# q bias seeded into PSUM by ScalarE, output bias added to the residual, and the work behind the q products in another order

### Which function is being tuned?

```python
def layer(x, emb, mask, H):          # x: 512 x 512 per core, emb: 1024
    xn = layernorm(x) * w + b
    q = softmax(xn @ Wq + bq, over the columns of a head)
    k = softmax(xn @ Wk + bk, over the tokens, masked)
    v = (xn @ Wv + bv) * valid
    att = k^T v                      # per head
    y = q @ att                      # per head
    scale, shift = split(silu(emb) @ W_emb + b_emb)
    h = layernorm(y) * (1 + scale) + shift
    return x + silu(h) @ W_out + b_out
```

### What was edited?

The bias matmuls, their selector and their split rows are gone. The host hands over each q and output bias repeated on 128 partitions (1 MB for the four), loaded in two halves. ScalarE copies the q bias into the PSUM bank before each q product (`seed_q`), whose matmuls then add onto it. VectorE adds the output bias to the residual rows ahead of the attention sums (`bias_residual`). The film shift has a turn bank of its own, and it and q tile 2 are turned before the last four matmuls of q product 3. VectorE makes the film scale early and adds the shift later (`add_film_shift`), divides y 1 right after it has normalised y 0, and divides y 2 before it normalises y 1. y 0 is turned ahead of q 3, and y 1 after two matmuls of output product 0 where it was four. GpSimd makes the last low part of the layer 0 output weights only when y 0 is normalised.

```diff
...
@@ -104,9 +103,7 @@
 
 
         params = sb("params", [P, LAYERS, PARAMS])
-        bias_rows = sb("bias_rows", [P, DIM])
-        bias_split = sb("bias_split", [P, DIM], F32R)
-        bias_selector = sb("bias_selector", [P, len(BIASED), P], F32R)
+        bias_spread = sb("bias_spread", [P, len(BIASED), DIM])
         bias_v = sb("bias_v", [P, BIAS_V_COLS])
...
@@ -316,11 +313,10 @@
                 weights = of_layer(0, NAMES[0][K]).rearrange("(c p) n -> p c n", p=P)
                 sp.dma_start(raw[:, 0, c, :], weights[:, c, :]).then_inc(first_k_loaded[c], 16)
 
-            def load_biases():
-                sp.dma_start(bias_v[:, :], a["bias_v"]).then_inc(bias_v_loaded, 16)
-                sp.wait_ge(bias_rows_zero, 1)
-                for row in (0, BIAS_LOW_ROW):
-                    sp.dma_start(bias_rows[row:row + len(BIASED), :], a["biases"]).then_inc(bias_rows_loaded, 16)
+            def load_biases(layer):
+                n = LAYERS * layer
+                sp.dma_start(bias_spread[:, n:n + 2, :].rearrange("p n d -> p (n d)"),
+                             a["biases"][:, n * DIM:(n + 2) * DIM]).then_inc(bias_loaded[layer], 16)
 
...
@@ -337,7 +333,11 @@
             for n in range(1, len(RAW_ORDER)):
                 load_raw(n)
                 if RAW_ORDER[n] == ("weights", 0, Q):
-                    load_biases()
+                    sp.dma_start(bias_v[:, :], a["bias_v"]).then_inc(bias_v_loaded, 16)
+                if RAW_ORDER[n] == ("film", 0, 3):
+                    load_biases(0)
+                if RAW_ORDER[n] == ("weights", 1, V):
+                    load_biases(1)
             stores = 0
             for t in range(TILES):
...
@@ -364,12 +363,6 @@
                     for c in range(CHUNKS):
                         if between and n * CHUNKS + c in between:
                             between[n * CHUNKS + c]()
-                        if bias_first and n == 0 and c == 0:
-                            pe.matmul(bank[:, columns], bias_selector[:, BIASED.index((m, layer)), :],
-                                      alternating(bias_split[:, :])[:, columns.start // 2:columns.stop // 2, :],
-                                      start=True, stop=False)
-                            if m == O and t:
-                                pe.wait_ge(g_high_ready, (TILES - 1) * layer + t)
                         if n == 0 and first_high:
                             pe.wait_ge(first_high[0], first_high[1] + c + 1)
                         if t == 0 and lhs is turned_high:
@@ -381,8 +374,8 @@
                                 pe.wait_ge(w_low_ready[m], low_count(m, layer, c))
                         pairs = alternating(rhs[m][:, c, :])[:, columns.start // 2:columns.stop // 2, :]
                         mm = pe.matmul(bank[:, columns], lhs[:, t, c, :], pairs,
-                                       start=(not bias_first and c == 0 and n == 0),
-                                       stop=(c == CHUNKS - 1 and n == 2))
+                                       start=(m != Q and c == 0 and n == 0),
+                                       stop=(c == CHUNKS - 1 and n == 2), skip_group_check=(m == Q))
                 return mm
 
             def turn(bank, tile, t, done):
@@ -414,6 +407,8 @@
                     pe.wait_ge(qT_ready, nth(layer, t - 2))
                 elif t == 0:
                     pe.wait_ge(film_added, 2 * layer + 1)
+                if t == TILES - 1:
+                    pe.wait_ge(film_added, 2 * layer + 2)
                 turn(t % 2, q, t, qT_psum)
 
             def turn_y(layer, t):
...
@@ -465,16 +460,13 @@
                 product(w_bank(V, t), V, layer, t, None, between).then_inc(v_psum, 1)
 
             def project_q(layer, t, between=None):
-                if t == 0:
-                    pe.wait_ge(bias_selector_ready, 1)
-                    pe.wait_ge(bias_split_step, 2)
-                w_bank_free(layer, Q, t)
+                pe.wait_ge(q_seeded, nth(layer, t))
                 product(w_bank(Q, t), Q, layer, t, None, between=between).then_inc(q_psum, 1)
 
             def project_out(layer, t, between=None):
                 w_bank_free(layer, O, t)
-                if t == 0:
-                    pe.wait_ge(film_added, 2 * (layer + 1))
+                if t:
+                    pe.wait_ge(g_high_ready, (TILES - 1) * layer + t)
                 for columns, bank in out_pieces(layer, t):
                     if columns.start:
                         pe.wait_ge(y_ready, nth(layer, t))
@@ -532,7 +524,7 @@
 
             def turn_film_shift(layer):
 
-                w_bank_free(layer, O, 0)
+                pe.wait_ge(qT_ready, nth(layer, 1))
                 pe.wait_ge(film_weighted, EMB_CHUNKS * (layer + 1))
                 for c in range(CHUNKS):
                     mm = pe.transpose(film_shift_psum[:, c, :], film_shift_rows[:, c * P:(c + 1) * P], ident[:, :])
@@ -589,15 +581,13 @@
                 project_q(layer, 2)
                 attend(layer, 0)
                 turn_q(layer, 1)
-                project_q(layer, 3)
+                project_q(layer, 3, {LATE: lambda: (turn_film_shift(layer), turn_q(layer, 2))})
                 attend(layer, 1)
-                turn_q(layer, 2)
-                turn_film_shift(layer)
                 attend(layer, 2)
+                turn_y(layer, 0)
                 turn_q(layer, 3)
-                turn_y(layer, 0)
                 attend(layer, 3)
-                project_out(layer, 0, {MIDDLE: lambda: turn_y(layer, 1)})
+                project_out(layer, 0, {EARLY: lambda: turn_y(layer, 1)})
                 project_out(layer, 1, {MIDDLE: lambda: turn_y(layer, 2)})
                 turn_y(layer, 3)
                 project_out(layer, 2)
...
@@ -791,20 +781,13 @@
                 dve.wait_ge(film_turned, layer + 1)
                 groups = film_scale_psum.rearrange("p c (a b) -> p c b a", a=CHUNKS)[:, :, 0, :]
                 dve.tensor_reduce(film_sums[:, 0, :], groups, AX_X, ALU.add).then_inc(film_added, 1)
-
-            def make_film(layer):
-
...
@@ -812,9 +795,15 @@
                 dve.wait_ge(film_step, steps + 2)
                 dve.scalar_tensor_tensor(out=scale, in0=scale, scalar=1.0, in1=param(FILM_SCALE),
                                          op0=ALU.add, op1=ALU.mult).then_inc(film_step, 1)
+                dve.tensor_tensor(shift_, shift_, param(FILM_EMB_BIAS + CHUNKS), ALU.add).then_inc(film_step, 1)
+
+            def add_film_shift(layer):
+                shift_ = film_shift[:, layer, :]
+                dve.wait_ge(film_summed, layer + 1)
+                dve.tensor_reduce(film_sums[:, 1, :], film_shift_psum, AX_X, ALU.add).then_inc(film_added, 1)
+                dve.wait_ge(film_added, 2 * layer + 2)
+                dve.wait_ge(film_step, FILM_STEPS * layer + 4)
                 dve.tensor_tensor(shift_, shift_, film_sums[:, 1, :], ALU.add).then_inc(film_step, 1)
-                dve.wait_ge(film_step, steps + 4)
-                dve.tensor_tensor(shift_, shift_, param(FILM_EMB_BIAS + CHUNKS), ALU.add).then_inc(film_step, 1)
 
             def divide_y(layer, t):
 
@@ -854,7 +843,14 @@
                 dve.tensor_tensor(turned_low[:, 0, :, :], turned[:, 0, :, :], turned_high[:, 0, :, :], ALU.subtract)\
                    .then_inc(g_low_ready[0], 1)
 
+            def bias_residual(layer, t):
+                if t == 0:
+                    dve.wait_ge(bias_loaded[layer], 16)
+                dve.tensor_tensor(x_rows[:, t, :], x_rows[:, t, :], bias_spread[:, BIASED.index((O, layer)), :],
+                                  ALU.add).then_inc(res_biased, 1)
+
             def add_out(layer, t):
+                dve.wait_ge(res_biased, nth(layer, t))
                 for n, (columns, bank) in enumerate(out_pieces(layer, t)):
                     dve.wait_ge(o_psum, nth(layer, t) + n)
                     dve.tensor_tensor(x_rows[:, t, columns], x_rows[:, t, columns], bank[:, columns], ALU.add)\
@@ -909,7 +905,12 @@
                     raise_k_max(layer, 3)
                 make_k_shift(layer)
                 weight_film(layer, range(EMB_CHUNKS - 2))
-                copy_film(layer)
+                if layer == 0:
+                    copy_film(layer)
+                for t in range(TILES):
+                    bias_residual(layer, t)
+                if layer:
+                    copy_film(layer)
                 sum_attention(layer)
                 take_q(layer, 0)
                 add_film(layer)
@@ -919,15 +920,15 @@
                 take_q(layer, 2)
                 divide_y(layer, 0)
                 y_moments_of(layer, 0)
+                add_film_shift(layer)
                 take_q(layer, 3)
                 normalise_y(layer, 0)
-                make_film(layer)
                 divide_y(layer, 1)
                 y_moments_of(layer, 1)
+                divide_y(layer, 2)
+                normalise_y(layer, 1)
                 high_of_first_gated(layer)
```

(55 more changed lines are left out.)

### What does the profiler show before the change?

One profiled execution on the slowest core, in us unless ns is written; L12 is line 12 of the kernel. 1 busy time (PEld: TensorE's weight loads), 2 busy tenths in 40 slices (PEclk: granted clock), 3 DMA queues, 4 the chain that ended last, 5 costly groups with the idle time before them and its releaser, 6 DMA issues.

```text
span 141.0 us, 2378 instructions; the slowest of 8 cores (138.9 to 141.0 us)
## 1 busy us (share of the span) xinstructions
PE 131.3 (93%) x882; PEld 108.4 (77%) x882; DVE 99.1 (70%) x206; ACT 75.3 (53%) x152; POOL 68.4 (49%) x86
## 2 busy tenths in 40 slices
PE   7894999999999999969999999999999999799992
PEld 7873778867788789856688888768778899686791
DVE  0289744659959997989879864469239967999431
ACT  4064378953549293666476669707370232955910
POOL 7359257948909999710655232920078001014530
PEclk9999599999999999999999999999999999999999
DMA  3899999988962967149930000018000000000322
GB/s 76 213 209 306 363 331 310 314 176 194 301 263 26 349 232 250 48 149 267 367 114 0 0 0 0 0 23 278 2 5 2 0 0 0 0 0 5 127 90 81
DMA packets 10539, 19.27 MB, mean 137 GB/s; under 512 B 1048, under 2 KB 1432, under 8 KB 10528
## 3 DMA queue, kind: packets, MB, share of 16 engines
q1 hardware_dynamic: 10528, 19.13, 43.4%
HBM read 18.08 MB, written 1.05 MB: 136 GB/s over the span
## 4 chain that ended last, share of the span: by engine, by line
PE 75%; DVE 8%; DMA 6%; ACT 6%; SPq 2%; issue 1%; DVEq 0%
PE psum_w L383 38%; PE psum_k L383 17%; PE psum_t L390 7%; DMA raw_weights<-in_L_cond_Wk 6%; PE psum_k L510 4%; PE psum_t L522 3%; PE psum_k L497 2%; ACT turned L1007 2%; PE psum_w L368 2%; PE psum_k L450 1%; DVE normed L844 1%; DVE q_max L729 1%; DVE q L731 1%; DVE k_max L744 1%; SPq L317 1%
## 5 line engine op out<-in xcount | busy, mean ns | idle before, releaser
L967 ACT ACTIVATE turned<-psum_t,params 128x128 f32<-128x128 f32 x32 | 12.0, 456 | 9.3 <-PE psum_t L390 8.1
L1103 POOL TENSOR_TENSOR y_rstd<-y_var,minus_half 128x1 f32<-128x1 f32 x8 | 4.6, 572 | 25.4 <-DVE y_var L840 25.4
L1007 ACT ACTIVATE turned<-psum_t,film_shift,film_scale 128x128 f32<-128x128 f32 x32 | 12.0, 458 | 8.2 <-PE psum_t L390 8.2
L776 DVE SCALAR_TENSOR_TENSOR film_shift_rows<-raw_weights,emb_cols,film_shift_rows 128x512 f32<-128x512 f32 x14 | 15.6, 1116 | 0.5
L1118 POOL TENSOR_TENSOR w_low_o<-raw_weights,w_high_o 128x512 fp32r<-128x512 f32 x8 | 10.4, 1322 | 10.6 <-ACT w_high_o L955 10.6
L1118 POOL TENSOR_TENSOR w_low_q<-raw_weights,w_high_q 128x512 fp32r<-128x512 f32 x8 | 11.6, 1468 | 7.5 <-ACT w_high_q L955 5.0
L980 ACT ACTIVATE v<-psum_w,v_mask 128x512 f32<-128x512 f32 x8 | 5.5, 688 | 14.9 <-PE psum_w L383 14.9
L383 PE MATMUL psum_k<-w_high_k,turned_high 128*128 128x512 f32 x32 | 10.9, 428 | 2.3 <-ACT w_high_k L955 2.0
L1118 POOL TENSOR_TENSOR w_low_k<-raw_weights,w_high_k 128x512 fp32r<-128x512 f32 x7 | 9.4, 1360 | 5.4 <-ACT w_high_k L955 3.9
L1118 POOL TENSOR_TENSOR w_low_v<-raw_weights,w_high_v 128x512 fp32r<-128x512 f32 x8 | 10.9, 1394 | 2.1 <-ACT w_high_v L955 2.1
L996 ACT ACTIVATE q<-q 128x512 f32<-128x512 f32 x8 | 5.1, 632 | 12.6 <-DVE q L731 12.6
(11 more groups left out here) (135 smaller groups left out, 326.4 us busy)
## 6 DMA issues: line engine op xcount, KB each, us to landing
raw_weights<-in_L_cond_film_emb_W SPq DMA_DIRECT2D x4, 1024.0 KB, 13.6
raw_weights<-in_L_cond_W_emb SPq DMA_DIRECT2D x4, 1024.0 KB, 9.0
raw_weights<-in_L_cond_Wv SPq DMA_DIRECT2D x2, 1024.0 KB, 8.3
raw_weights<-in_L_cond_Wq SPq DMA_DIRECT2D x2, 1024.0 KB, 10.6
x_rows<-in_x SPq DMA_DIRECT2D x4, 256.0 KB, 6.8
raw_weights<-in_L_cond_Wk SPq DMA_DIRECT2D x4, 256.0 KB, 6.3
raw_weights<-in_L_cond_Wk SPq DMA_DIRECT2D x1, 1024.0 KB, 9.0
raw_weights<-in_L_cond_film_out_W SPq DMA_DIRECT2D x1, 1024.0 KB, 6.9
```

The lines of the kernel that those rows point to most:

```text
L776: dve.scalar_tensor_tensor(out=film_shift_rows[:, :], in0=weights, scalar=scale, in1=film_shift_rows[:, :], op0=ALU.mult, op1=ALU.add)\
L967: act.activation(turned[:, t, c, :], first_xT(c) if first else psum_t[:, t % 2, c, :], ACT.Identity, scale=params[:, layer, LN_SCALE + c:L ...
L1007: act.activation(turned[:, t, c, :], psum_t[:, t % 2, c, :], ACT.Silu, scale=film_scale[:, layer, c:c + 1], bias=film_shift[:, layer, c:c ...
```

### How fast was the old version?

| | before |
|---|---|
| time, median of 3 runs | 142.64 us (142.41 to 142.76) |
| profiled execution, its own time | 142.74 us |
| its span on the slowest core | 141.0 us (cores 138.9 to 141.0) |
| TensorE busy | 131.3 us, 93% |
| VectorE busy | 99.1 us, 70% |
| ScalarE busy | 75.3 us, 53% |
| GpSimd busy | 68.4 us, 49% |
| HBM read | 18.08 MB |

### Faster or slower?

The edit cost 3.0% of the run time.

| | before | after |
|---|---|---|
| time, median | 142.61 us (141.73 to 143.62, 10 runs) | 147.78 us (145.75 to 148.72, 10 runs) |
| ratio | 1 | 1.030, 95% interval 1.0245 to 1.0362 |
| TensorE busy, profiled execution | 131.3 us | 131.3 us |
| VectorE busy | 99.1 us | 106.4 us |
| span by core | 138.9 to 141.0 us | 142.6 to 146.9 us |

The kernel became 3.0% slower; 1.2% faster was forecast. The medians lie 3.6% apart; the ratio leaves out executions in which one die ran longer at a lower granted clock, and the profiled one after (148.72 us) is of that kind. Its cores are therefore read one by one, and stretches on all of them are compared.

A forecast was written before the change was run, and what follows sets the result against it. TensorE was taken to bound the kernel almost everywhere (busy 131.3 of 141.0 us). Gains of 0.7 + 0.8 + 0.8 = 2.3 us, less charges of 0.2 and 0.4, gave net 1.7 us: 140.9 us, range 139.9 to 142.2.

The forecast's parts named there:

- 2.3 us of gains: Sum of the gains: attention product 3 in layer 0 0.7, output product 1 over both layers 0.8, output bias products 0.8 us.
- 0.6 us of costs: Sum of the charges: 0.2 us for the residual additions and 0.4 us for the bias load.
- the second for a gain: Layer 0: y normalisation runs 1.49 us beside a GpSimd subtract; attention product 3, waiting 1.39 us for y 1, starts 0.7 earlier.
- charged 0.4 us: Bias load of 1 MB, queued ahead of the layer 0 output weights that ScalarE already awaits 0.69 us: 0.4 us lost.
- a stall of 3 us: Bias loads land 3 us later than assumed and ScalarE and VectorE stand still: 143.3 us; chance of slower 0.09.
- charged 0.2 us: Four residual additions, 0.68 us each, must fit before the attention sums, where VectorE idled 1.90 us: 0.2 us lost.
- 0.7 us earlier: Layer 0: attention product 3 stops waiting for y 1 and waits only for the last q: 0.7 us gained.
- the last q 0.4 us later: Layer 0: turns moved inside q product 3 make the last q about 0.4 us later.
- the 0.9 forecast: Layer 0 behind attention product 3: output product 1 starts 0.4 us earlier, output products 1 to 3 lose 0.5 of bias.
- 0.7 less: Layer 1: output product 1 starts 0.4 us earlier, output products 1 to 3 lose 0.3 us of bias.
- held by the table load: Layer 1: the table load holds attention product 3 with or without the change, so nothing is gained there.

### Why was the prediction wrong?

The prediction expected 2.3 us of gains, charged 0.6 us of costs and so forecast 140.9 us; the kernel took 3.0% longer than before.

**The main cause was not in the sum.** The change let VectorE make the film scale early, and the prediction gave that no price. The change put four 128x4 steps between q tiles 0 and 1 of layer 0, a stretch that decides when ScalarE can copy q 0 and TensorE start attention product 0. GpSimd subtracts weights there without a break. A step then takes up to 1.3 us instead of 0.16, the four together 3.3 to 4.5 us by core, and attention product 0 waits 4.8 us on the slowest core. The kernel before with these four steps moved, and nothing else, took 150.93 us against 143.84 (ratio 1.046, 1.036 to 1.056). With GpSimd made to wait until the steps were done, every step behind its last subtraction took 0.16 us at the same place. In the traces of all eight kernels, on all cores, each film step above 0.25 us (99 of them) ended within 0.03 us of the end of a GpSimd subtraction that was under way beside it. So it is what runs beside them, not their size or place, that stretches them.

The Trainium skill, page SBUF — State Buffer, section "Who interferes with whom", says that a VectorE instruction with two SBUF inputs contends with a GpSimd instruction that reads SBUF, that the shared pair of ports is an exclusive lock, and that issue order decides who blocks. The traces agree: all four steps have two SBUF inputs, a stretched one ends with a GpSimd subtraction of 1.2 us, and the reduction from PSUM just ahead of them takes 0.16 us beside the same GpSimd work. The kernel before already showed such collisions: a weighting of the v bias (two SBUF inputs) of 1.28 us that took 0.29 in the changed kernel, and a y normalisation of 1.49 us that was 0.54 in layer 1. The prediction used the second for a gain and did not ask where the moved steps would land.

**The load was under-priced.** It was charged 0.4 us, with a stall of 3 us as the strongest way to a slower kernel. Added alone to the kernel before, the loads cost 2.2% (147.18 against 143.35 us, interval 1.0155 to 1.0285), about 3.2 us. They delay the layer 0 output weights queued behind them, whose conversion stands on ScalarE ahead of the exponential of q 1 and the copy of q 0: ScalarE waited 1.5 to 4.1 us there by core, against 0 to 1.6 before. With half of them moved behind those weights (steps moved back too), that wait fell from 2.2 to 3.7 us to 0.1 to 1.5. The mechanism was in the sum, and its size was too small: eight times by this run, and about five times by the changed kernel with the steps moved back, where leaving the loads out took the ratio from 1.016 to 1.003, some 1.9 us.

**The two costs overlap.** Alone they are 4.6% and 2.2%, the whole change is 3.0%. Both delay the same attention product, and it waits for the later of them. With the four steps of layer 0 moved back alone, the kernel took 146.03 us (before 143.84, ratio 1.016); with the loads left out as well, 144.83 us (before 143.35, ratio 1.003, 0.9985 to 1.0075). The start of attention product 0, counted from the attention sums, came 4.2 us later with the steps alone, 2.1 with the loads alone and 3.3 with the whole change, which takes q tile 0 1.0 us earlier. How the difference between 6.8% and 3.0% divides between overlap and gains was not separated further.

**The clock adds to it.** Behind the 4.75 us of idle time TensorE was granted 0.50 of full speed for the next 2.2 us, and attention product 0 took 2.13 us instead of 1.09; on two of the eight cores it took 1.17. No term stood for that.

**What was right.** The residual additions, charged 0.2 us, fitted in VectorE's idle time (1.90 us before, 0.32 after on the slowest core). The y normalisation lost its collision (1.49 to 0.54 us), and attention product 3 no longer waits for y 1.

**The gains, 2.3 us forecast, came out smaller or were paid back.** In layer 0 attention product 3 was to start 0.7 us earlier, once it no longer waited for y 1, with the last q 0.4 us later. The last q is taken 1.2 us later with the steps moved back (5.6 us after the start of attention product 0, mean of the cores, against 4.4 before). The turns of the film shift and of q 2 (0.44 each), which now stand inside its product, are most of that, and its copy stands behind a table load of 1.28 us on ScalarE. So attention product 3 came 9.7 us after attention product 0, against 9.8 before: 0.1 us gained, and in the changed kernel, with its lower clock, 0.9 lost (10.7). From there to the first product of layer 1 it took 14.9 us where it was 15.5: 0.6 of the 0.9 forecast.

In layer 1 the run from the attention sums to the end took 36.0 us before and 36.2 after, where 0.7 less was forecast. Attention product 3 was to start as before, held by the table load. It starts 1.0 us later after the attention sums (19.15 against 18.19 us, alike on all cores): the weighting of the v bias takes 1.50 us where it took 0.84 (GpSimd subtracts weights beside it in both kernels), and the two turns, ahead of the last q, push the table load itself back. The prediction had put this at nothing. From there to the end it took 0.8 us less in the mean (17.0 against 17.9), about the 0.7 forecast, and that did not quite pay for it.

With the loads left out and the steps moved back, the time was no better than before (1.003). The steps met GpSimd again at their new place: on the five cores where two of them were stretched, the stretch from attention product 0 to the attention sums of layer 1 took 53.3 to 55.7 us, and on the one core where none was it took 51.9, against 53.0 before. With the loads in place and the steps moved back it took 52.3 in the mean. So the rest of the change looks worth about 1 us in layer 0 where nothing collides; no run shows that in the time of the whole kernel.

### What carries over to other kernels?

Before moving even a 0.16 us VectorE instruction with two SBUF inputs, look in the trace at what GpSimd does where it will land. A chain of n small steps can cost up to n GpSimd instructions there, and a place that is free in one schedule may not be in the next. A load used late still delays what is queued behind it, so price it at the first wait of the next transfer. When two waits end at the same instruction, undoing one shows only the difference to the other: measure each alone from the kernel before as well.

### What did the runs show of the hardware?

- A small VectorE step that is stretched beside a GpSimd subtraction ends within 0.03 us behind it (all 99 above 0.25 us in these traces), and GpSimd's next subtraction has begun by the time VectorE starts its own next step. The second and third step, each of which waits for the result before it, took 1.19 to 1.22 us on every core of the changed kernel. The fourth waits for no result of the third, and took 1.3 us on five cores and 0.15 on three, beside the same GpSimd work; what decides between the two was not found.
- 1 MB more of loads, 5% of 19.3 MB, was worth 2.2% of the time, though the DMA queues moved almost nothing for long stretches (0 GB/s from about 81 to 99 us of core 1 after).
- The start, up to the attention sums of layer 0, varies by 2 to 4 us between cores in all these kernels. It goes in part with the granted clock from 10 to 20 us: the five cores at 0.66 or 0.67 took 43.2 to 44.3 us, those at 1.00 took 39.9 to 43.6. What lowers the clock on some cores and not on others was not looked into.
